# Two cross attentions without loops over the batches, with other pieces and another order in the second

## What was changed

In both cross attentions every engine's program is written out over the batches; batch numbers are constants. In the second, the keys' pieces become 402, 400, 400 and 399 keys, the values' pieces eight instead of seven (three of them of one chunk), `fold_rows` comes a step later, the values' first part of a batch's first pair comes after the turned scores and the piece, and ScalarE's cast of a context goes in halves over four steps instead of two. `beside` admits a step before the body's first, for the sixteenth piece. In the shortened parts, `SEG` becomes `KEYS` and `bodies(engine, body)` becomes `bodies(body)` in every engine's program.

```diff
...
         LAG = 2

-        def bodies(eng, body):
-
-            body(0, True, False)
-            with eng.Fori(1, B // 2 - 1) as i:
-                body(i * 2, False, False)
-            body(B - 2, False, True)
+        def bodies(body):
+
+            for b in range(0, B, 2):
+                body(b, b == 0, b == B - 2)

         def turned_count(b, t):

...
                             turn_result(t - LAG - 1)

-                for b in range(0, B, 2):
-                    body(b, b == 0, b == B - 2)
+                bodies(body)

             @block.scalar
...
             return a.rearrange("p (b i) -> p b i", b=B)

-        VG = [range(2 * n, min(2 * n + 2, MC)) for n in range(-(-MC // 2))]
-
-        PIECES = [("k", n, j) for n in range(KC) for j in range(len(SEG))] + [("v", n, cs) for n, cs in enumerate(VG)]
+        KEYS = ((0, 402), (402, 400), (802, 400), (1202, M - 1202))
+        VG = [range(0, 2), range(2, 4), range(4, 6), range(6, 7), range(7, 9), range(9, 10), range(10, 12), range(12, MC)]
+
+        PIECES = [("k", n, j) for n in range(KC) for j in range(len(KEYS))] + [("v", n, cs) for n, cs in enumerate(VG)]
         NP = len(PIECES)
-        NKP = KC * len(SEG)
+        NKP = KC * len(KEYS)
         RING = [pK[:, 0, :], pK[:, 1, :]] + [pS[:, BANK * j:BANK * j + BANK] for j in range(3)]
...
         def beside(t, half):

             i = 2 * (t % PAIRS) + half
-            return i if 0 <= t < T2 and i < NP else None
-
-        def bodies(eng, body):
-
-
-            body(0, True, False)
-            with eng.Fori(1, B // 2 - 1) as i:
-                body(i * 2, False, False)
-            body(B - 2, False, True)
+            return i if t < T2 and i < NP else None
+
+        def bodies(body):
+
+            for b in range(0, B, 2):
+                body(b, b == 0, b == B - 2)

         with nc.Block() as block:
...
                         if j == 0:
-                            sp.wait_ge(kv_lo, 1 + b * NP + len(SEG) * (n + 1))
+                            sp.wait_ge(kv_lo, 1 + b * NP + len(KEYS) * (n + 1))
                         if not first:
...
                 load_weights(m, d, sp, "a1")
-                with sp.Fori(1, B - 2) as b:
+                for b in range(1, B - 2):
                     stack_keys(b, False, False)
...
                         w = slice(P * n, P * n + P)
-                        s, z = SEG[x]
+                        s, z = KEYS[x]
                         for a, (st, mv) in enumerate(((wh[:, 0, w], c.ah), (wh[:, 0, w], c.al), (wl[:, 0, w], c.ah),
...
                             s = slice(P * ch, P * ch + r)
-                            o = dst[0:r, D * (ch % 2):D * (ch % 2) + D]
+                            o = dst[0:r, D * (ch - x[0]):D * (ch - x[0]) + D]
                             for a, (st, mv) in enumerate(((c.ah, wh[:, 0, w]), (c.ah, wl[:, 0, w]), (c.al, wh[:, 0, w]),
...
                     def beside_piece(t, half):
                         i = beside(t, half)
                         par = t // PAIRS
-                        if i is not None and not (last and par):
-                            piece(b + par + 1, 1 - par, i, pK[:, i % 2, :], 1)
-
-                    for t in range(T2 + 2 if last else T2):
+                        if i is not None and not (last and par > 0):
+                            piece(b + par + 1, (par + 1) % 2, i, pK[:, i % 2, :], 1)
+
+                    for t in range(T2 + 3 if last else T2):
                         now, before = t < T2, least + 1 <= t <= T2
                         if now:
                             for j in (1, 0):
                                 scores(t, j)
-                        if t - 2 >= least:
+                        if least <= t - 3 and (t - 3) % PAIRS == PAIRS - 1:
+                            fold_rows((t - 3) // PAIRS)
+                        valued = least <= t - 2 < T2
+                        first_pair = (t - 2) % PAIRS == 0
+                        if valued and not first_pair:
                             values(t - 2, 0)
                         if before:
                             turned_scores(t - 1, 0)
                         beside_piece(t, 0)
+                        if valued and first_pair:
+                            values(t - 2, 0)
                         if now:
                             for j in (2, 3):
                                 scores(t, j)
                         if before:
                             turned_scores(t - 1, 1)
-                        if t - 2 >= least:
+                        if valued:
                             values(t - 2, 1)
                         beside_piece(t, 1)
-                        if t - 2 >= least and (t - 2) % PAIRS == PAIRS - 1:
-                            fold_rows((t - 2) // PAIRS)
                         if now:
                             turn_maximum(t)

...
                     def beside_piece(t, half):
                         i = beside(t, half)
                         par = t // PAIRS
-                        if i is not None and not (last and par):
+                        if i is not None and not (last and par > 0):
                             if i == NKP:
                                 act.wait_ge(av_done, 1 + k0 + par * PAIRS)
-                            piece(b + par + 1, 1 - par, i, pK[:, i % 2, :], True)
+                            piece(b + par + 1, (par + 1) % 2, i, pK[:, i % 2, :], True)
+
+                    def next_high(par, part, half):
+
+                        if half == 0:
+                            act.wait_ge(kv_mm, 1 + (b + par + 1) * NP)
+                            o, src = high_context(act, c0, b + par + 2, hl[par], part)
+                            act.activation(o[:, 0:HALF], src[:, 0:HALF], ACT.Copy)
+                        else:
+                            hi, src = ((hl[par].ah, c0.stA), (hl[par].bh, c0.stB))[part]
+                            act.activation(hi[:, HALF:M], src[:, HALF:M], ACT.Copy).then_inc(cast, 1)

                     for t in range(T2 + 3 if last else T2):
...
                             beside_piece(t - 1, 1)
+                        if not last and t % PAIRS in (2, 3, 4, 5):
+                            next_high(t // PAIRS, (t % PAIRS - 2) // 2, t % 2)
                         if before:
                             exponents(t - 1, 0)
                         beside_piece(t, 0)
                         if before:
                             exponents(t - 1, 1)
-                        if not last and t % PAIRS in (2, 3):
-                            par = t // PAIRS
-                            act.wait_ge(kv_mm, 1 + (b + par + 1) * NP)
-                            o, src = high_context(act, c0, b + par + 2, hl[par], t % PAIRS - 2)
-                            act.activation(o, src, ACT.Copy).then_inc(cast, 1)

                 for n in range(KC):
...
                     def beside_piece(t, half):
                         i = beside(t, half)
                         par = t // PAIRS
-                        if i is not None and not (last and par):
-                            piece(b + par + 1, 1 - par, i, pK[:, i % 2, :])
+                        if i is not None and not (last and par > 0):
+                            piece(b + par + 1, (par + 1) % 2, i, pK[:, i % 2, :])

                     for t in range(T2 + 2 if last else T2):
...
```

More of the change, by code:

```diff
@@ L399, in _ @@
                     load_slice0(sp, d, c0, 1, n)
-                bodies(sp, body)
+                bodies(body)
             @block.gpsimd
@@ L427, in _ @@
                     pool.memset(a[:, :, M0:MP], 0.0).then_inc(padded, 1)
-                bodies(pool, body)
+                bodies(body)
                 pool.wait_ge(m.w0_loaded, m.w0_n)
@@ L545, in body @@
                                 act.activation(o.rearrange("p o r -> p (o r)"), pV[:, n, :], ACT.Copy).then_inc(uhi_done, 1)
-                bodies(act, body)
+                bodies(body)
             @block.vector
@@ L590, in body @@
                             dve.tensor_tensor(bb, pV[64:128, 1, :], bb, ALU.subtract).then_inc(ulo_done, 1)
-                bodies(dve, body)
+                bodies(body)
 def l0x_output(nc, m, d):
@@ L1498, in _ @@
                 pe.wait_ge(q_done, KC)
-                bodies(pe, body)
+                bodies(body)
             @block.scalar
```

## The program it belongs to

```python
# first: 16 heads of 64
q, k, v = x @ Wq, context @ Wk, context @ Wv
attn = softmax(einsum('bhid,bhjd->bhij', q, k) * 64 ** -0.5)
out = einsum('bhij,bhjd->bhid', attn, v).reshape(B, Nq, 1024) @ Wo + bo
...
# second: 16 heads of 16
q = (x @ Wq.T + bq).reshape(b, l, 16, 16)
kv = (y @ Wkv.T + bkv).reshape(b, m, 16, 32)
k, v = kv[..., :16], kv[..., 16:]
att = softmax(einsum('blhd,bmhd->blmh', q, k) / 4, axis=2)
out = einsum('blmh,bmhd->blhd', att, v).reshape(b, l, 256) @ Wo.T + bo
```

## Where the time went without the edit

| what | value |
|---|---|
| median of 3 runs | 1126.77 us (1123.83 to 1128.06) |
| profiled execution, its own time | 1120.98 us |
| span of the profiled execution | 1119.2 us |
| TensorE matmuls busy | 953.7 us (85%) |
| VectorE busy | 647.2 us (58%) |
| ScalarE busy | 585.2 us (52%) |
| GpSimd busy | 639.1 us (57%) |
| mean granted TensorE clock | 0.919 |

### Profiler output for the unedited kernel

How to read it: one execution, slowest core, us unless ns; L and a number is a source line. 1 busy time by engine, 2 the same in 40 slices (tenths; PEclk the granted TensorE clock), 3 DMA queues, 4 the chain that set the end, 5 groups by cost and what they waited for, 6 DMA issues and landing times. The chain is left out here.

```text
span 1119.2 us, 25004 instructions
## 1 busy us (share of the span) xinstructions
PE 953.7 (85%) x9476; PEld 659.4 (59%) x9476; DVE 647.2 (58%) x1401; ACT 585.2 (52%) x898; POOL 639.1 (57%) x363
## 2 busy tenths in 40 slices
PE   6789999999999999978866976988886988876766
PEld 2257777777777777755344544665664665654443
DVE  4634555554455554533574755777774776755675
ACT  4545555555555555532724344777574675532646
POOL 4157777777777877440124633987783886663000
PEclk9899999999999999988885988999997999966878
DMA  9189999999999996842201059434433432202000
GB/s 313 47 133 175 178 181 172 173 173 175 173 180 176 176 176 125 132 68 63 103 2 48 12 129 238 113 82 116 115 79 94 112 78 60 57 1 81 1 1 19
DMA packets 243695, 126.70 MB, mean 113 GB/s; under 512 B 223185, under 2 KB 224610, under 8 KB 242402
## 3 DMA queue, kind: packets, MB, share of 16 engines
q1 hardware_dynamic: 243586, 125.16, 53.4%
HBM read 48.81 MB, written 0.52 MB: 44 GB/s over the span
## 5 line engine op out<-in xcount | busy, mean ns | idle before, releaser
L415 POOL TENSOR_TENSOR pl<-prob,ph 128x1604 bf16<-128x1604 f32 x64 | 206.6, 3227 | 130.3 <-ACT ph L538 130.3
L1342 POOL TENSOR_TENSOR x_low<-x_prob 128x1024 bf16<-128x1024 f32 (+1 forms) x128 | 198.9, 1573 | 98.5 <-ACT x_prob L1535 94.0
L493 PE MATMUL pU<-ctx_nh,pth 128*128 128x192 bf16 (+1 forms) x832 | 205.6, 247 | 3.8 <-DMA ptl<-pl 3.7
L531 ACT ACTIVATE prob<-pS,nmax 128x1604 f32<-128x1604 f32 x64 | 102.3, 1598 | 201.0 <-DVE nmax L571 201.0
L493 PE MATMUL pU<-ctx_nh,ptl 128*128 128x192 bf16 (+1 forms) x832 | 205.4, 247 | 0.0
L493 PE MATMUL pU<-ctx_nl,pth 128*128 128x192 bf16 (+1 forms) x832 | 205.4, 247 | 0.0
L465 PE MATMUL pS<-ctx_ah,quA 128*128 128x400 bf16 (+1 forms) x512 | 152.0, 338 | 9.4 <-ACT prob L531 6.1
L564 DVE TENSOR_REDUCE mx<-pS 128x1 f32<-128x802 f32 x128 | 124.8, 992 | 21.9 <-PE pS L473 13.4
L581 DVE TENSOR_SCALAR u<-pU,rinv 128x192 f32<-128x192 f32 x64 | 26.7, 418 | 144.9 <-PE pV L501 142.9
L538 ACT ACTIVATE ph<-prob 128x1604 bf16<-128x1604 f32 x64 | 98.6, 1540 | 6.5 <-ACT prob L531 0.9
L1535 ACT ACTIVATE x_prob<-x_pE 128x1024 f32<-128x1024 f32 x64 | 65.5, 1023 | 61.1 <-PE x_pE L1432 60.8
(11 more groups left out here) (410 smaller groups left out, 2236.9 us busy)
## 6 DMA issues: line engine op xcount, KB each, us to landing
x_ks<-x_kh SPq DMA_DIRECT2D x128, 100.1 KB, 2.2
stN<-in_ctxn SPq DMA_DIRECT2D x24, 288.0 KB, 3.5
x_ks<-x_kl SPq DMA_DIRECT2D x64, 100.1 KB, 2.2
x_stA<-in_ctxT SPq DMA_DIRECT2D x8, 800.5 KB, 5.3
x_stB<-in_ctxT SPq DMA_DIRECT2D x16, 400.2 KB, 7.4
stA<-in_ctxT SPq DMA_DIRECT2D x8, 400.5 KB, 4.2
stA<-in_ctxT SPq DMA_DIRECT2D x8, 400.0 KB, 3.9
stN<-in_ctxn SPq DMA_DIRECT2D x8, 384.0 KB, 3.7
```

Of the source, the lines that this page charges most:

```text
L415: pool.tensor_tensor(pl[:, k, 0:M0], prob[:, k, :], ph[:, k, 0:M0], ALU.subtract).then_inc(lo_done, 1)
L493: mm = pe.matmul(pU[:, 0:DC], pr[0:w, k, n, :], cx[0:w, n, :], start=(n == 0 and a == 0), stop=(n == MC - 1 and a == 2))
L531: act.activation(prob[:, k, :].rearrange("p (n c) -> p n c", n=4), banks[:, :, 0:KW], ACT.Exp, bias=nmax[:, k:k + 1], scale=SCALE, accum_o ...
L1342: pool.tensor_tensor(low[:, k, chunks, :], prob[:, k, chunks, :], high_bits(k, chunks), ALU.subtract).then_inc(low_done, 1)
```

## Measured

The edit saved 2.5% of the run time.

| | before | after |
|---|---|---|
| median | 1127.41 us (1123.83 to 1131.80, 4 runs) | 1099.39 us (1095.58 to 1101.81, 4 runs) |
| ratio after to before, 95% interval | | 0.9747 (0.9702 to 0.9792) |
| span of the profiled execution | 1119.2 us | 1093.8 us |
| mean granted clock of TensorE | 0.919 | 0.930 |
| first to last exponents of the second cross attention ("the stage") | 321.9 us | 298.6 us |

What follows compares the result with a forecast made beforehand. The prediction took TensorE as never idle in the first cross attention, gaining zero there; in the second, 8.7 + 1 + 7 + 3.6 = 20 us, taken as 18 us for overlap, gave 1109 us, between 1099 and 1119 us.

Steps and rivals of the forecast that it cites:

- The first cross attention gains nothing: First cross attention: TensorE is never idle and had no loop there, so unrolling the other four engines gains zero.
- The fear that straight code on all engines would slow it down: First cross attention: fetching five straight programs delays each of 64 pairs 0.4 us, costing 26 us, 1135 us; slower 0.04.
- The loop's branch costs 8.7 us and about 1 us of slow clock: Second cross attention, near 838 us: straight code removes waits of 4.2 and 4.5 us and about 1 us of slow clock.
- The waits for the fold and for the copied rows, 11.2 us in all, of which 7 us are gained: Second cross attention, changes of batch: reordering TensorE's work hides most of two waits, gaining 7 of 11.2 us.
- Half casts, 3.6 us: ScalarE, second cross attention: half casts over four steps save 0.3 us for each of twelve context casts, 3.6 us.
- Even pieces, zero: Second cross attention: almost equal key segments even out steps, but one more value piece per batch cancels that; zero.
- The sum, 20 us, taken as 18 us for overlap: Whole kernel: 8.7 + 1 + 7 + 3.6 = 20 us gained, taken as 18 us because some gains overlap.

## Review

### Why the direction was right and the size too small

"The stage" is the second cross attention from its first to its last exponents, read from one profiled execution of each kernel; its eight batches take some 38 us each, and a plain batch is one without a spell of lower clock and without the loop's branch. The main causes of the 2.5% (ratio 0.9747) are two, and experiments separate them. One is the single branch back of TensorE's loop in the second cross attention: with all loops out and nothing else changed, the kernel took 1115.01 us against 1125.59 us (ratio 0.9918, 0.9893 to 0.9944), and the stage 311.4 us instead of 321.9 us. The other is the order of TensorE's work at a change of batch (the fold of the finished pairs a step later, the first pair's values behind the turned scores and the piece): with it added, and no other part of the change, the kernel took 1101.14 us (ratio 0.9812, 0.9776 to 0.9848) and the stage 297.9 us, as short as the changed kernel's 298.6 us. That is 10.5 us and 13.5 us of the stage. In the whole kernel's time the two parts give 1.9% of the 2.5%, with intervals that overlap (0.9776 to 0.9848 and 0.9702 to 0.9792); whether the rest is real is open.

Step by step:

- **The first cross attention gains nothing.** Right: TensorE was busy 60.00 of 60 us from 300 to 360 us before and after, and the span from the first to the last exponents went from 423.9 to 423.4 us. The fear that straight code on all engines would slow it down at a DMA share of 0.97 did not come true (0.98 after).
- **The loop's branch costs 8.7 us and about 1 us of slow clock.** Right in mechanism and nearly in size: the loops out alone saved 10.5 us. With TensorE's loop alone out the stage was 311.7 us, so it is TensorE's loop and not the other engines'; the branch is the part of it with the time, 3.96 us when taken. The batch with the branch took 50.3 us, plain ones 38.8 us, which is 11.5 us; two visible waits are 8.7 us of it. The other 2.8 us lie in steps just behind them, at a clock of 0.72 in 849 to 856 us, and are not split further.
- **The waits for the fold and for the copied rows, 11.2 us in all, of which 7 us are gained.** This step failed in size: the order was put at 7 us, and the stage gained 13.5 us by it. The waits themselves came near the forecast. With the loops alone out they were 11.6 us (6.9 for the fold, 4.7 for the copied rows), with the order added no matmul waits for them, and 4.0 us came back as longer waits for VectorE's negated rows (5.6 to 9.6 us), where 4.2 us had been reckoned to return. All of TensorE's idle time in the stage fell from 45.5 to 36.4 us, 9.1 us; a plain batch fell from 38.74 to 37.41 us, which over seven changes of batch is 9.3 us. What the term put at nothing is TensorE's own work: its busy time in the stage fell from 265.9 to 261.6 us, 4.4 us, with the same number of matmuls on record (3513) and the mean granted clock up from 0.94 to 0.95. The busy time is rough, as the ends of matmuls are modelled. With the loops alone out, batches of 40.3 and 40.4 us stood beside plain ones of 38.7 us, with a clock of 0.80 and 0.78 around a change of batch; with the order added one such batch (38.9 us against 37.4 us) was left among the middle ones. Whether the shorter waits kept the clock up is not shown: in the changed kernel with the old order put back no such spell came in the plain batches either, so the order alone does not decide it, and what does stays open.
- **Half casts, 3.6 us.** Wrong, this step failed too: with whole casts put back the changed kernel took 1100.95 us (ratio 0.9812, 0.9754 to 0.9870; interval overlapping), the stage 298.9 us against 298.6 us, and its plain batches 37.5 us instead of 37.8 us. The delay that the forecast saw is real, 0.42 us in each of the two steps that hold a whole cast (0.3 us was forecast). It had no term for the delay that the half casts bring themselves: each stands right ahead of exponents, and the first step of a plain batch took 5.67 us with them and 4.90 us without, the fourth 4.66 and 4.37 us.
- **Even pieces, zero.** Right, as far as one run shows: with the old pieces put back the stage took 298.3 us against 298.6 us.
- **The sum, 20 us, taken as 18 us for overlap.** The overlap did not show: loops and order added up in full (10.5 and 13.5 us, against 23.3 us for the whole change). The ratio puts the gain at 28.5 us, 23.5 to 33.6 us, and 0.9747 of the first median of before, 1126.77 us, is 1098.3 us, just below the range of 1099 to 1119 us; the changed kernel's own median, 1099.39 us, is just inside it. The sum failed by the term for the order, 6.5 us too small, and by the deduction of 2 us for overlap. That it came no further off is luck: the half casts' 3.6 us, which did not come, made up for more than half of the order's.

The stage's 23.3 us and the 28.5 us of the medians differ by 5.2 us that no part of the change is shown to give. The two need not be at odds: the profiled execution of before (1120.98 us) was shorter than its median, and spans of one kernel varied by some us (1093.8 to 1099.6 us for the changed one, with clocks of 0.930 to 0.922).

The old order put back into the changed kernel cost only 0.48 us in a plain batch, while adding the new order to the kernel without loops gave 1.33 us. So half casts and new pieces, one or both, shorten a plain batch with the old order by 0.45 us (38.74 to 38.29 us) and lengthen one with the new order by 0.41 us (37.41 to 37.82 us). An undo of the order alone understates what it gives, and only undoing it and adding it show that.

### What to carry to other kernels

Look for the source line of a hardware loop in the trace and read the longest branch of each engine: a taken branch of the engine that sets the time can cost microseconds (3.96 us here), while the others' cost nothing here, so unroll that engine first. Where the busiest engine waits for a short result of a slower one (a fold of finished rows, a copy out of a buffer), put the next independent work of the same engine ahead of it; here the two waits, 11.6 us, went in full, and 4.0 us came back at another wait. Count what comes back, and read busy time and clock as well as waits: here another 4.4 us were less busy time of TensorE, at a mean clock of 0.95 instead of 0.94. Before moving work on a second engine, look at what it will stand ahead of. Undo a part and also add it alone before saying what it is worth.

### What the runs showed of the hardware

- TensorE's branch back took 3,962 ns, the same branch not taken 79 ns; ScalarE's, VectorE's and GpSimd's took 40 to 78 ns. After 2.4 us of work TensorE waited for another 4.5 us with nothing in the profile to release it. One packet of 0.02 MB on the instruction queue falls into each of the two waits. In straight code the same queue moved 28 packets in the stage (31 with the loop), and the matmuls' "issue" waits were 0.9 us in all. The Trainium skill, "Runtime: NRT & Kernel Launch", section "Instruction fetch mechanics", says: "A taken branch whose target isn't in the current 2-page window forces a DMA fetch of the target page before execution can continue". The trace agrees by the times of the first packet (it starts in the wait, before TensorE's next matmul at 841.90 us), and has the second wait, 2.4 us of work later, on top; why there is a second is open.
- In the last batch of the changed kernel, which has no pieces, the mean granted clock is 0.67 where five batches with pieces had 1.00. The rows are a batch with pieces, the last batch up to the fall of the clock, and from there to its end (us, then TensorE's busy time first; the clock is the third number from the end):

```profile
800.50:838.30 37.80, 34.57 (x467) 25.07 (x466) 29.58 (x65) 27.27 (x47) 31.35 (x20) 1.00 0.45 110
```

```profile
951.00:960.60 9.60, 7.03 (x99) 4.96 (x99) 5.59 (x13) 4.72 (x10) 7.05 (x6) 1.00 0.01 2
960.60:984.00 23.40, 18.10 (x199) 13.36 (x198) 11.27 (x24) 8.65 (x13) 13.53 (x9) 0.50 0.01 1
```

  The last batch's steps take up to 5.4 us at the lower level, against 4.2 us at the higher one: its seven steps, with less work, take 34.6 us, 4.9 us each, where the eight of a batch with pieces take 37.8 us, 4.7 us each.
